# Splitting the output store, moving the squaring to ScalarE and reordering the weight loads in an RWKV and FFN layer

## The diff under test

Three edits. In `ffn_pair` the load of weight block m into `fkb` is emitted in iteration m, ahead of the `fvb` load and of the fillers of that iteration, and no longer one iteration earlier. In `kk_evac` the square runs on ScalarE as an activation, no longer on VectorE as a product. In `stage_tail` the one store of the chunk becomes four, each emitted by `post_cb` after its slice of `Q` is written; all four write the name `od{h}`.

```diff
--- before.py
+++ after.py
@@ -818,22 +818,16 @@
                      bias_close, fillers=None):
             for cho in range(2):
                 pend = []
-                if cho == 0:
-                    E("q_sync", lambda e: e.dma_start(
-                        out=fkb[:, 0:1024], in_=scr_blk[0, :, 0:1024]),
-                      reads=[blkn + "@0", blkn + "@1"],
-                      writes=["fkb0"], tag=f"{tagp}b0")
                 for m in range(FT):
                     par = m % 2
                     sl = (m // 2) % 2
-                    if cho == 0 and m + 1 < FT:
-                        mp, pp = m + 1, (m + 1) % 2
-                        E("q_sync", lambda e, mp=mp, pp=pp: e.dma_start(
-                            out=fkb[:, 1024 * pp:1024 * (pp + 1)],
-                            in_=scr_blk[mp // 2, :,
-                                        1024 * (mp % 2):1024 * (mp % 2 + 1)]),
+                    if cho == 0:
+                        E("q_sync", lambda e, m=m, par=par: e.dma_start(
+                            out=fkb[:, 1024 * par:1024 * (par + 1)],
+                            in_=scr_blk[m // 2, :,
+                                        1024 * (m % 2):1024 * (m % 2 + 1)]),
                           reads=[blkn + "@0", blkn + "@1"],
-                          writes=[f"fkb{pp}"], tag=f"{tagp}b{mp}")
+                          writes=[f"fkb{par}"], tag=f"{tagp}b{m}")
                     if par == 0:
                         E("q_sync", lambda e, m=m, cho=cho, sl=sl: e.dma_start(
                             out=fvb[:, 1024 * sl:1024 * (sl + 1)],
@@ -870,10 +864,9 @@
                     out=bigbf[:, 512 * m:512 * (m + 1)], in_=ps[:],
                     func=AF.Relu),
                   reads=[psn], writes=[bbuf(m)], tag=f"{hh}_re{m}")
-                E("vector", lambda e, m=m: e.tensor_tensor(
+                E("scalar", lambda e, m=m: e.activation(
                     out=bigbf[:, 512 * m:512 * (m + 1)],
-                    in0=bigbf[:, 512 * m:512 * (m + 1)],
-                    in1=bigbf[:, 512 * m:512 * (m + 1)], op=OP.mult),
+                    in_=bigbf[:, 512 * m:512 * (m + 1)], func=AF.Square),
                   reads=[bbuf(m)], writes=[bbuf(m)], tag=f"{hh}_sq{m}")
 
             def comb1(cho):
@@ -950,12 +943,11 @@
             hh = f"h{h}"
             for j in range(TT):
                 ln_tile(f"{hh}_pl2", j, T2, "T2", "B", zt2, "zt2")
-            ln_fin(f"{hh}_pl2", T2, "T2", Q, "Q", "B")
-            E("q_gpsimd", lambda e, h=h: e.dma_start(
-                out=out_h[HALF * h:HALF * (h + 1)].rearrange(
-                    "(j p) n -> p j n", p=128),
-                in_=Q[:].rearrange("p (j n) -> p j n", j=4)),
-              reads=["Q"], writes=[f"od{h}"], tag=f"{hh}_out")
+            ln_fin(f"{hh}_pl2", T2, "T2", Q, "Q", "B",
+                   post_cb=lambda j: E("q_gpsimd", lambda e, h=h, j=j: e.dma_start(
+                       out=out_h[HALF * h + 128 * j:HALF * h + 128 * (j + 1)],
+                       in_=Q[:, 1024 * j:1024 * (j + 1)]),
+                       reads=["Q"], writes=[f"od{h}"], tag=f"{hh}_out{j}"))
 
         def mk_fillers(h):
             def fillers(m, cho):
```

## The computation

```python
# x is (8, 4096, 1024); _shift moves the sequence by one step
xn = _ln(x); xp = _shift(xn)
k = (xn*mix_k + xp*(1-mix_k)) @ Wk           # the same for v and r
wkv = _wkv(k, v, time_decay, time_first)     # a scan over the sequence
x1 = x + sigmoid(r) * wkv @ Wo
yn = _ln(x1); yp = _shift(yn)
kk = square(relu((0.5*yn + 0.5*yp) @ Wfk))   # Wfk 1024 x 4096
a = x1 + sigmoid(yn @ Wfr) * (kk @ Wfv)      # Wfv 4096 x 1024
x2 = layernorm(x + a)
h = layernorm(x2)
y = silu(h @ dequant(fc1_q) + fc1_bias)      # 1024 x 4096
z = y @ dequant(fc2_q) + fc2_bias            # 4096 x 1024
out = layernorm(x2 + (x2 + 0.5*z))
```

## Baseline

| | before |
|---|---|
| median of 3 runs | 4554.24 us (4542.21 to 4556.97) |
| the profiled execution, its time | 4548.76 us |
| its span, slowest core | 4547.2 us (all cores 4499.7 to 4547.2) |
| TensorE busy (matmul) | 2958.3 us, 65% |
| VectorE busy | 1479.9 us, 33% |
| ScalarE busy | 1083.9 us, 24% |
| mean DMA rate | 115 GB/s |
| chain that ended last | PE 44%, DMA 20%, DVE 19%, ACT 8%, issue 7% |

### Its profile

How to read it: one execution, slowest core, us unless ns; L and a number is a source line. 1 busy time by engine, 2 the same in 40 slices (tenths; PEclk the granted TensorE clock), 3 DMA queues, 4 the chain that set the end, 5 groups by cost and what they waited for, 6 DMA issues and landing times.

```text
span 4547.2 us, 40595 instructions; the slowest of 8 cores (4499.7 to 4547.2 us)
## 1 busy us (share of the span) xinstructions
PE 2958.3 (65%) x11611; PEld 1206.4 (27%) x11840; DVE 1479.9 (33%) x2843; ACT 1083.9 (24%) x1670; POOL 168.7 (4%) x292
## 2 busy tenths in 40 slices
PE   1111269978658765868576946786587658684866
PEld 0000023223223322323132312332233223331322
DVE  2321133431642155212622163216421552136221
ACT  1122132213131313222232123131313132222221
POOL 2112201110000000000000000000000000000000
PEclk9555566679779887989688967987798879897988
DMA  6555446543223331324132422333233313241333
GB/s 153 147 168 183 156 151 178 186 131 111 105 83 110 103 122 54 127 84 138 63 106 83 130 88 85 117 109 101 89 111 102 120 53 127 89 142 69 105 91 113
DMA packets 260842, 521.07 MB, mean 115 GB/s; under 512 B 26081, under 2 KB 81633, under 8 KB 250386
## 3 DMA queue, kind: packets, MB, share of 16 engines
q1 hardware_dynamic: 178096, 387.52, 26.5%
q0 software_dynamic: 24192, 79.28, 5.5%
q10 hardware_dynamic: 58338, 51.66, 4.0%
HBM read 457.54 MB, written 60.82 MB: 114 GB/s over the span
## 4 chain that ended last, share of the span: by engine, by line
PE 44%; DMA 20%; DVE 19%; ACT 8%; issue 7%; DVEq 1%; POOL 1%; ACTq 1%; SPq 0%; POOLq 0%
PE psO L809 15%; PE psB L847 9%; PE psA L847 9%; DMA fvb<-s_w 4%; DMA fvb<-s_fv 3%; DVE stB_sum L498 2%; DVE bigbf L581 2%; DMA s_fv<-stb 2%; DVE sc_bb L572 2%; PE psO L614 2%; DMA stf<-L_attn_Wfk 2%; DVE sc_aa L662 2%; DVE sc_bb L673 2%; PE psA L435 2%; PE psB L435 2%
## 5 line engine op out<-in xcount | busy, mean ns | idle before, releaser
L809 PE MATMUL psO<-fvb,bigbf 128*128 128x512 bf16 x4012 | 1053.7, 395 | 255.1 <-DMA fvb<-s_w 73.6
L809 PEld LDWEIGHTS psO<-fvb,bigbf 128*128 128x128 bf16 x4096 | 391.2, 100 | 863.7 <-issue 479.2
L614 PE MATMUL psO<-bigbf,wsm 128*128 128x512 bf16 x993 | 294.8, 458 | 383.5 <-ACT rsg L706 247.0
L847 PE MATMUL psA<-TB,fkb 128*128 128x512 bf16 x2008 | 514.0, 399 | 38.9 <-DMA fkb<-s_fk 31.8
L847 PE MATMUL psB<-TB,fkb 128*128 128x512 bf16 x1999 | 510.2, 397 | 18.0 <-DMA fkb<-s_fk 6.9
L873 DVE TENSOR_TENSOR bigbf<-bigbf 128x512 bf16<-128x512 bf16 x256 | 108.3, 425 | 705.0 <-ACT bigbf L869 705.0
L940 DVE SCALAR_TENSOR_TENSOR T<-Q,psO 128x512 f32<-128x512 f32 x64 | 44.0, 688 | 849.0 <-PE psO L933 844.0
L545 PE MATMUL psT<-ident_sb,ztm 128*128 128x128 bf16 x512 | 69.6, 293 | 344.0 <-DVE ztm L524 204.5
L614 PE MATMUL psA<-bigbf,wsm 128*128 128x512 bf16 x255 | 101.9, 526 | 294.3 <-DVE sc_ekv L651 89.6
L847 PEld LDWEIGHTS psA<-TB,fkb 128*128 128x128 bf16 x2048 | 206.4, 102 | 310.9 <-issue 106.0
L847 PEld LDWEIGHTS psB<-TB,fkb 128*128 128x128 bf16 x2048 | 203.5, 102 | 297.4 <-issue 96.2
(11 more groups left out here) (136 smaller groups left out, 2985.4 us busy)
## 6 DMA issues: line engine op xcount, KB each, us to landing
fkb<-s_fk SPq DMA_DIRECT2D x256, 256.0 KB, 2.9
fvb<-s_fv SPq DMA_DIRECT2D x256, 256.0 KB, 2.9
fkb<-s_w SPq DMA_DIRECT2D x256, 256.0 KB, 2.8
fvb<-s_w SPq DMA_DIRECT2D x256, 256.0 KB, 2.9
stq<-L_ffn_fc_q ACTq DMA_DIRECT2D x128, 256.0 KB, 4.3
x<-xcore SPq DMA_DIRECT2D x8, 2048.0 KB, 8.6
wsm<-s_wk SPq DMA_DIRECT2D x16, 1024.0 KB, 7.0
wsm<-s_wv SPq DMA_DIRECT2D x16, 1024.0 KB, 9.0
```

The lines of the kernel that those rows point to most:

```text
L614: E("tensor", lambda e, mo=mo, k=k, ps=ps, wt=wt: e.matmul(ps[:], wt[:, 1024 * (k % 4) + 128 * mo:1024 * (k % 4) + 128 * (mo + 1)], bigbf[ ...
L809: E("tensor", lambda e, mm=mm, j=j, mpar=mpar, sl=sl: e.matmul(psO[j][:], bigbf[:, 512 * mm + 128 * j:512 * mm + 128 * (j + 1)], fvb[:, 10 ...
L847: E("tensor", lambda e, m=m, k=k, ps=ps, par=par: e.matmul(ps[:], fkb[:, 1024 * par + 128 * k:1024 * par + 128 * (k + 1)], TB[:, 512 * k:5 ...
```

## Measured

Slower: a run takes 2.0% more time than it did.

The changed kernel is slower. The ratio of its time to that of the kernel before is 1.0202, with a 95% interval of 1.0163 to 1.0242; on 4554.24 us that is 4646 us, 92 us more. (The medians of all ten runs of each, 4665.97 and 4557.45 us, hold some runs in which a die had a lower clock; the ratio leaves those out.)

What follows compares the result with a forecast made beforehand. The prediction took each chunk's tail and the middle of its first feed-forward pass, where the next chunk's input is fetched, to set the sum: 4554 + 117 - 39 = 4632 us, taken as 4625, range 4580 to 4665.

Steps and rivals of the forecast that it cites:

- Three round trips of roughly 5 us, some 15 us per chunk, 105 us in seven chunks: Chunk tail: VectorE's write of each next slice of Q waits for the previous store to land; +105 us over seven chunks.
- VectorE's line is what attention runs on, so chunks pay fully: Chunk tail: the next chunk's attention runs on VectorE's line, so seven chunks pay the some 15 us fully, 105 us.
- The last chunk pays 12 us more: Tail of the last chunk: it pays about 15 + 4.9 - 7.9 = 12 us.
- The square on ScalarE frees 3 us per chunk: Middle of the first feed-forward pass: the square follows ReLU in about 0.6 us, so TensorE resumes 3 us sooner.
- The load of x is issued 2.5 us sooner: Middle of the first feed-forward pass: the x load, no longer behind the next weight block's load, issues some 2.5 us earlier.
- 5.5 us for seven chunks, 39 us: Middle of the first feed-forward pass: the moved square and earlier x load save 5.5 us for seven chunks, -39 us.

## Review

### Why the prediction was right, and where its terms were off

The main cause of the loss is a wait that no line of the diff shows. The scheduler knows the output tile Q by one name. With one store per slice, VectorE's write of slice j+1 has to wait until the store of slice j has landed: 24 waits, 124.3 us on the slowest core, 5.2 us each. With the four slices of Q under four names and nothing else changed the stretch that holds the tail fell from 153.5 us back to 136.4 us per chunk (137.4 before) and the ratio from 1.020 to 0.986 (the names also freed 4 us per chunk in the feed-forward passes); with the single store put back it fell to 137.8 us and the ratio to 0.9935; with the split alone it rose to 153.8 us.

- *Three round trips of roughly 5 us, some 15 us per chunk, 105 us in seven chunks.* Right in kind and nearly in size: 16.1 us per chunk, 113 us. That the size came so near is in part luck. The forecast took 4.9 us for a store of 512 KB from loads of 512 KB made during the weight conversion, and hardly a store took that. Where no weight load travels beside it, a store lands in 2.9 us, and it is 4.45 us from one slice to the next (0.81 us of work, 3.64 us of wait). The third store of a chunk usually meets the 1 MB loads of the next chunk's weights and lands in 7.0 us (median of 56; 2.9 to 10.4). Two cheap round trips and a dear one make up nearly the three equal ones of the forecast. The Trainium skill, in DMA: Bandwidth & Descriptors, section "Anatomy of one DMA — SWDGE (gpsimd) path", puts a transfer at about 2.0 us plus its bytes over 436 GB/s, for 512 KB an estimate of 3.2 us and for 2 MB of 6.8. The traces have 2.9 us for the small store with no load beside it, and 7.0 to 8.6 us for the large one on the slowest core before. By either, four stores in line cost more than one.
- *VectorE's line is what attention runs on, so chunks pay fully.* Right. Of the 124.3 us the last tail holds 10.9, which leaves 16.2 us of VectorE's wait in each of the other seven, and the stretch grew by 16.1. TensorE's wait for VectorE's mixes (its input of the next chunk) grew from 57 to 177 us, mean of the eight cores.
- *The last chunk pays 12 us more.* It paid 8.4: from the first slice of Q to the end 20.7 us against 12.3. No load travels beside the stores there, so the three waits are 3.6 us each, 10.9 in all and not 15; and the last small store is done 2.1 us sooner after its issue than the large one (6.1 against 8.2 us to the core's end).
- *The square on ScalarE frees 3 us per chunk.* Right: with the square alone moved, 2.9 us. It is not a faster instruction (0.63 us for 0.43 us) but a shorter queue. VectorE had the four pieces of the normalize ahead of it (L524, 3.57 us); now ReLU, square and matmul follow directly in the kernel after:

```profile
1871.67 0.58 ACT L863 ACTIVATE bigbf<-psB 128x512 bf16<-128x512 f32 x1
1871.94 3.57 DVE L524 TENSOR_SCALAR ztm<-x,stA_m,stA_rs 128x1024 bf16<-128x1024 f32 x4 [3.69 <-ACT stA_rs L520]
1872.34 0.63 ACT L867 ACTIVATE bigbf<-bigbf 128x512 bf16<-128x512 bf16 x1
...
1873.12 1.02 PE L809 MATMUL psO<-fvb,bigbf 128*128 128x512 bf16 x4 [3.83 <-ACT bigbf L867]
```

From ReLU to matmul it is 1.45 us, where it was 4.32 before. That difference, 2.9 us, is the whole gain of the moved square. All other squares moved too, 256 in all, and took 107 us off VectorE; that bought nothing that can be seen.

- *The load of x is issued 2.5 us sooner.* 2.1 us sooner, and with the new order alone the stretch is 2.4 us shorter. The load itself took hardly longer: 9.3 us against 8.9, median over the eight cores from the third chunk on. (The page's medians for the slowest core alone, 10.3 against 8.6, are of eight loads that run from 8 to 24 us.)
- *5.5 us for seven chunks, 39 us.* 5.3 us in each of the six chunks that could be compared, 32 us. The first chunk, with its weight conversion running, shows no gain: from the start to the second chunk's first weight load the cores took 1158.9 us on average against 1154.7, with about 2 and 3.5 us of uncertainty. Counting it was the mis-sized term here.

The terms summed to 4632 us and the forecast was then set to 4625, for no reason in the rows; the measured 4646 is 21 us above it, 14 above the sum. Two terms were off to the one side, 8 us more stall and 7 us less gain, and one to the other, 4 us less at the end.

### What to carry to other kernels

Before a transfer is cut into pieces, look at what the dependency tracker calls the buffer. If all pieces share a name, each piece of compute waits for the landing of the piece before, and overlap turns into a row of round trips; cut the names first. Then ask whether the pieces still gain anything: with the names cut, four stores and one gave the same ratio here, 0.986. And an operation is worth moving for the queue that it leaves or joins at the one place where something waits for it: its own duration and the busy shares of the two engines said nothing here.

### What the runs showed of the hardware that was not expected

A 512 KB store from GpSimd's queue took longer, often by double, where loads of another queue travelled beside it. Over the eight cores of the kernel after, the 154 stores that no load of `wsm` overlapped landed in 2.9 to 4.7 us, median 2.9. The 98 that two 1 MB loads overlapped took up to 10.4 us, median 6.1. The wait of VectorE behind such a store was 7.11 us at 1687.32; where VectorE no longer waited, GpSimd did, 7.54 us.
